# Leaving out TensorE products on constants between the stages of a mixture and deformable-convolution kernel

## The edit

The function `keep_warm` and its nine calls, 49 products in all (98 MATMUL instructions in the trace), are left out. Every wait and every other instruction keeps its place.

```diff
--- before.py
+++ after.py
@@ -741,12 +741,6 @@
         def _(pe):
             mm, lnw, g2, g8 = pe.matmul, cst[:, C_LN:C_LN + P], cst[:, C_G2:C_G2 + P], cst[:, C_G8:C_G8 + P]
 
-            def keep_warm(b, n):
-
-
-                for _ in range(n):
-                    mm(bank[b][0:CB, 0:P], c1w[:, 0, 0, :], c1w[:, 0, :, :].rearrange("p k c -> p (k c)"), start=True, stop=True)
-
             def raw_conv(t):
 
                 if t == 0:
@@ -774,8 +768,6 @@
 
                 if l == 0:
                     pe.wait_ge(ld_cst, 16)
-                else:
-                    keep_warm(5, 4)
                 pe.wait_ge(pool_ready, l + 1)
                 for k in range(KD):
                     ins = mm(bank[4][:, 0:B], lnw, pool[:, k, :], start=k == 0, stop=k == KD - 1)
@@ -896,14 +886,12 @@
                 mixture(l)
 
 
-            keep_warm(5, 2)
             pe.wait_ge(ffn_ready, NL)
             for k in range(KD):
                 for h in range(2):
                     ins = mm(bank[0][h * CB:(h + 1) * CB, 0:HALF], c1w[:, 0, k, :], ffn[:, k, h * HALF:(h + 1) * HALF],
                              start=k == 0, stop=k == KD - 1)
             ins.then_inc(c1f_done, 1)
-            keep_warm(5, 8)
 
             def off_conv(w, b=3):
 
@@ -1043,7 +1031,6 @@
             products(0, [1])
             pe.wait_ge(g_ready[0], 1)
             off_conv(1)
-            keep_warm(5, 3)
             turn(0)
             pe.wait_ge(om_t_ready, 1)
             turn_ninth(0)
@@ -1095,17 +1082,14 @@
                     pe.wait_ge(g_ready[0], n + 2)
                     off_conv(v + 2)
             l6, l7 = TILES - 2, TILES - 1
-            keep_warm(4, 8)
             pe.wait_ge(LB.g_mu, TILES)
             var2(l7)
-            keep_warm(4, 8)
             pe.wait_ge(LB.z_c, 2 * l7)
             conv3(LB, l7, 0)
             var3(l6, 3)
             pe.wait_ge(LB.g_sd, TILES)
             mean3(l7)
             conv3(LB, l7, 1, 0)
-            keep_warm(4, 12)
             pe.wait_ge(LB.z_sd, l7)
             var3(l7, 3)
```

## What the kernel has to compute

```python
def mixture(x):                       # twice
    xn = layer_norm(x.mean(axis=(2, 3))) * gamma + beta
    combine = top-2 softmax of (xn @ wg.T + bg)            # 8 experts
    h = silu(einsum('bd,ehd->beh', xn, w1) + b1)           # hidden 1024
    f = einsum('bed,be->bd', einsum('beh,edh->bed', h, w2) + b2, combine)
    return x + f[:, :, None, None]

def block(x, norm):                   # twice: batch norm, then group norm
    out = relu(norm(conv1x1(x, w1)))                       # 256 -> 64 channels
    off_x, off_y, m = conv3x3(out, w_off) + b_off          # 27 channels
    out = deform_conv3x3(out, off_x, off_y, sigmoid(m), w2)  # bilinear samples
    out = relu(norm(out))
    return relu(norm(conv1x1(out, w3)) + x)                # 64 -> 256 channels
```

## Baseline

| | |
|---|---|
| time, median of 3 | 536.48 us (535.75 to 536.97) |
| profiled execution, its own time | 536.68 us |
| span of its trace | 534.1 us |
| mean granted clock of TensorE | 0.985 |
| busy: TensorE / its weight loads | 490.2 us (92%) / 364.2 us (68%) |
| busy: VectorE / ScalarE / GpSimd | 346.7 us (65%) / 355.1 us (66%) / 30.2 us (6%) |
| chain that ended last | PE 61%, DVE 15%, ACT 10%, issue 7% |
| granted clock 154 to 159 / 160 to 163 / 514 to 517 us | 1.00 / 0.50 / 1.00 |
| granted clock 520 to 521 / 521 to 522 / 522 to 534 us | 1.00 / 0.73 / 0.50 |

### Profiler output for the unedited kernel

How to read it: one execution, slowest core, us unless ns; L and a number is a source line. 1 busy time by engine, 2 the same in 40 slices (tenths; PEclk the granted TensorE clock), 3 DMA queues, 4 the chain that set the end, 5 groups by cost and what they waited for, 6 DMA issues and landing times.

```text
span 534.1 us, 17891 instructions
## 1 busy us (share of the span) xinstructions
PE 490.2 (92%) x7824; PEld 364.2 (68%) x7824; DVE 346.7 (65%) x558; ACT 355.1 (66%) x661; POOL 30.2 (6%) x51
## 2 busy tenths in 40 slices
PE   3799999999989899999999999999999999989870
PEld 1289999999967666766767667667677675666550
DVE  5851003410129676777677767667979999999886
ACT  1252333533237878978787788868877888787766
POOL 0000000000000000000000000000010311303340
PEclk9999999999998999999999999999999999999995
DMA  8999996755000000000000000000000202112125
GB/s 338 414 421 417 328 407 264 269 214 226 1 2 4 4 3 1 4 3 2 2 2 3 3 2 4 2 3 2 3 4 1 82 4 80 44 41 80 40 84 194
DMA packets 12267, 53.45 MB, mean 100 GB/s; under 512 B 1176, under 2 KB 1432, under 8 KB 8096
## 3 DMA queue, kind: packets, MB, share of 16 engines
q1 hardware_dynamic: 12048, 52.19, 25.3%
q10 hardware_dynamic: 144, 0.13, 0.1%
HBM read 43.93 MB, written 8.39 MB: 98 GB/s over the span
## 4 chain that ended last, share of the span: by engine, by line
PE 61%; DVE 15%; ACT 10%; issue 7%; DMA 3%; POOL 2%; SPq 1%; ACTq 0%; DVEq 0%; POOLq 0%
PE psum L826 9%; PE psum L839 9%; PE psum L995 7%; PE psum L945 7%; PE psum L971 7%; PE psum L923 5%; PE psum L1004 4%; PE psum L766 4%; ACT g_sb L535 4%; DVE st L1291 3%; DMA x<-in_x 3%; DVE arena L1384 2%; PE psum L810 1%; PE psum L862 1%; SPq L320 1%
## 5 line engine op out<-in xcount | busy, mean ns | idle before, releaser
L995 PEld LDWEIGHTS psum<-s_src,g_sb 128*64 128x64 f32 x2560 | 79.8, 138 | 31.4 <-issue 22.6
L1291 DVE TENSOR_TENSOR st<-arena 128x576 f32<-128x576 f32 x128 | 90.7, 750 | 0.8
L995 PE MATMUL psum<-s_src,g_sb 128*64 128x64 f32 x2560 | 88.7, 224 | 0.0
L971 PE MATMUL psum<-c2w,out 64*64 64x320 f32 x1024 | 85.7, 445 | 1.5 <-DVE arena L1372 1.5
L535 ACT ACTIVATE g_sb<-psum 128x640 f32<-128x640 f32 x128 | 83.3, 708 | 1.5 <-PE psum L971 1.4
L527 ACT ACTIVATE s_src<-psum 128x1152 f32<-128x1152 f32 x64 | 72.0, 1125 | 10.0 <-PE psum L950 9.9
L945 PEld LDWEIGHTS psum<-cst,st 128*128 128x128 f32 x512 | 55.0, 141 | 26.6 <-issue 22.3
L449 ACT ACTIVATE s_src<-psum,cst 128x128 f32<-128x128 f32 x112 | 31.7, 367 | 59.4 <-PE psum L826 59.4
L945 PE MATMUL psum<-cst,st 128*128 128x128 f32 x512 | 70.3, 279 | 1.0 <-issue 0.8
L826 PE MATMUL psum<-st,arena 128*128 128x128 f32 x448 | 52.5, 276 | 0.0
L826 PEld LDWEIGHTS psum<-st,arena 128*128 128x128 f32 x448 | 52.0, 192 | 0.7 <-issue 0.2
(11 more groups left out here) (170 smaller groups left out, 628.0 us busy)
## 6 DMA issues: line engine op xcount, KB each, us to landing
arena<-in_w SPq DMA_DIRECT2D x32, 1024.0 KB, 11.8
x<-in_x SPq DMA_DIRECT2D x16, 512.0 KB, 9.9
out_y<-x SPq DMA_DIRECT2D x15, 512.0 KB, 3.1
c2w<-in_c2w SPq DMA_DIRECT2D x1, 640.0 KB
cst<-in_consts SPq DMA_DIRECT2D x1, 547.0 KB, 16.0
out_y<-x SPq DMA_DIRECT2D x2, 256.0 KB, 2.6
offw<-in_offw SPq DMA_DIRECT2D x2, 144.0 KB
c3w<-in_c3w SPq DMA_DIRECT2D x2, 128.0 KB
```

The source lines that it names most:

```text
L971: ins = mm(bank[(3, 6)[i] + h][tap * CB:(tap + 1) * CB, 0:GW], out1[r, c:c + PIX], c2w[r, l, tap, :], start=True, stop=True)
L995: ins = mm(bank[5][h * CB:(h + 1) * CB, c:c + PIX], g_sb[:, n % 2, i, h, j * CB:(j + 1) * CB], s_src[:, n % 2, chunk, i * PIX:(i + 1) * PI ...
L1291: dv.tensor_tensor(st[:, 2 * (n % 2) + h, :].rearrange("p (k a b) -> p k a b", k=TAPS, a=IMG_H), spread(hats[:, w % 4, h, q, 1], 3, full), ...
```

## On the chip

Change in run time: +0.43%.

Without the 49 products the kernel takes 538.9 us (median of 12; 536.92 us before, also 12), a ratio of 1.0043 with a 95% interval of 1.0031 to 1.0055: slower by about 2.3 us (0.0043 x 536.9); the two medians are 2.0 us apart.

The account below looks back on a forecast made before the run. TensorE was taken as the limit from 165 to about 500 us, with none of the 49 products there. The sum 536.5 - 0.6 + 1.6 + 0.5 = 538.0 us was rounded down for slack to 537.8 us, range 535.9 to 539.4 us.

Parts of the forecast that it names:

- 0.6 us given back by the products that stood in the way: Groups at 88.47 and 152.25 us: some 0.45 us and at most 0.1 to 0.2 us come back; other groups give nothing.
- 1.6 us lost in the drain: After 508 us: idle TensorE drops to 1.2 GHz; conv3, var3, mean3 lose 1.0 to 1.9 us, second conv3 some 0.3.
- 0.5 us lost at the start of the convolution stage: Near 155 us: a longer stretch at the low clock adds about 0.5 us.
- a convolution that the kernel before had run at both clocks: Offset convolution near 160 us: 3.05 us for 144 products, 1.89 for 133 at full clock, 1.5 times as long each.
- the second `conv3` of the drain: In the drain: no longer hidden and run at 1.2 GHz, it adds some 0.3 us.
- The first gain: At 88.47 us: first group delays the layer norm's mean, 1.02 us on the chain; some 0.45 us come back.
- The group at 152 us: At 152.25 us: takes 1.74 us but ends with the work it overlaps; at most 0.1 to 0.2 us come back.
- the rival that the forecast named: After 155.93 us: the 2.10 us instruction-supply stall may fall hidden, the 160 us clock dip goes; 535.2 us; chance of faster 0.13.

## Review

### Why the time rose as forecast, and which steps of the forecast failed

The forecast was 537.8 us, slower by 1.3 us; measured were 538.9 us and a ratio of 1.0043, about 2.3 us, inside the range of 535.9 to 539.4 us and on the side that was forecast. The sum had three terms: 0.6 us given back by the products that stood in the way, 1.6 us lost in the drain, 0.5 us lost at the start of the convolution stage. The first two were right within 0.2 us or so, the third had the wrong sign, and the total owes its place in the range in part to luck.

**The main cause is the half clock in the drain, and it was forecast.** After the last step of the loop TensorE only answers short requests of the group norms, and without the constant products it stands idle for 2.15 us before 509.8 us and for 3.09 us before 513.5 us. The granted clock falls from 1.00 to 0.50 between 508 and 510 us, from the 2.4 GHz level to that of 1.2 GHz, and the convolution `conv3` and the small products `var3` and `mean3` behind it take 2.08, 0.57 and 0.84 us on the chain where they took 1.13, 0.34 and 0.45. With `var2` before them (0.58 for 0.37 us), and nothing further lost behind them, the drain is 1.77 us longer. With the drain's 28 products alone left out the kernel measured a ratio of 1.0034 (1.0021 to 1.0046), 1.8 us, and with them alone kept 1.0018 (1.000 to 1.0037). The forecast had 1.6 us, priced from a convolution that the kernel before had run at both clocks; two of its parts were off and nearly made up for each other. It added 0.3 us for the second `conv3` of the drain, which did run at half clock (2.08 us for 1.13) but stayed off the chain and cost 0.01 us; and it left out `var2`, 0.21 us. The Trainium skill, "TensorE: Matmul & The Clock Gate", Part 1, says that the throttled clock is the default and that activity releases it; this trace agrees, with 1.00 up to 508 us, while TensorE is busy, and 0.50 from 510 us on, after the 2.15 us in which it is not.

**The first gain was forecast to within its size.** At the turn of the two mixtures, by the forecast, the first group of constant products held a small product back by 0.45 us. From the last products of the first mixture to the first expert of the second, 6.99 us became 6.56: 0.43 us. The group at 152 us, ahead of the convolution stage, was to give back 0.1 to 0.2 us and gave 0.02: from the end of the mixtures to the first offset convolution it is 2.76 us before and 2.74 after.

**The step that failed is the start of the convolution stage**, where a longer stretch at half clock was to cost 0.5 us. The stretch moved, from 160 to 154 us, and did not grow (some 3.4 us by the windows of either trace), and the profiled execution gained 1.3 us there. Before, the first offset convolution ran 1.89 us, stood 2.10 us with nothing to wait for, and ran 0.39 us more; after, it ran 3.37 us without a stall, and the second one ran at full clock. Half of the rival that the forecast named did happen: the stall, a delay of instruction supply, fell where it doesn't show; but the dip of the clock did not go with it. That these stalls are instruction supply is shown: all 43 of 0.2 us or more in the eight traces stand a multiple of 256 instructions apart, to within one, and end 1.2 to 1.6 us after a 16384 byte packet of the instruction queue. What the forecast did not follow through is that shortening the stream moves all the later stalls as well: a new one of 1.53 us stood in an offset convolution at 366.6 us, and the lead of about 2.2 us just before it was 0.4 us a few microseconds later. At the beginning of the drain the profiled execution was 0.36 us ahead, where the terms of the forecast put it 0.1 us ahead: that these agree is luck, as a gain of 1.3 us was forecast as a loss of 0.5, and then mostly lost again to later stalls.

**What the forecast lacked is that the front costs time in some executions only.** In the profiled execution the front had won 0.36 us by the beginning of the drain, and yet with only the front's 21 products left out the time is 1.0018 of before. Its executions lie from 535.9 to 540.1 us, the longer the lower their mean clock (0.987 or more to 0.979). By an estimate from these, a mean lower by 0.008 over 535 us is some 8.6 us more at half clock, which can cost up to 4.3 us, about as much as the executions are apart (4.2 us). Two causes were caught in the traces, each in one execution: with the 21 products moved to the start of the kernel the clock fell at the turn of the mixtures and the first expert took 5.16 us instead of 3.57; with only the 8 products there left out, a stall of 1.95 us in an offset convolution at 411 us was followed by seven microseconds at half clock, and the execution fell 4.1 us behind. The second of these comes from the place and length of a stall, not from the idle time at the turn of the mixtures: the clock stayed at 1.00 there. How often each happens, and so how the front's share divides between them, stays open; one trace was taken of each kernel. Leaving out the 13 products between the mixtures and the loop alone changed nothing that can be measured (1.0004, 0.9993 to 1.0015), and leaving out the 8 at the turn of the mixtures alone cost more (1.0042, 1.0027 to 1.0057) than leaving out all 21 (1.0018, 1.000 to 1.0037). So in front the loss is not a sum of what each group is worth; that moved stalls make the difference fits this, but isn't shown.

The two shares, 1.0034 for the drain and 1.0018 for the front, add up to 1.0052, and the whole change measured 1.0043 (1.0031 to 1.0055), so these two do agree within their intervals.

### What to carry to other kernels

Constant products pay where a chain of short steps on other engines is answered by TensorE and the answers are long enough to be felt: here 28 of them save 1.8 us in the drain. They delayed nothing there, as TensorE still stood idle for 0.26, 1.20 and 2.40 us behind the three groups. How many of the 28 are needed is open: with the last 12 left out the ratio was 1.0014 (0.9999 to 1.0029). Look for the granted clock in the windows, then for the products on the chain inside the half-clock stretch; a group with little of TensorE's work behind it on the chain can save little. Behind those last 12 stands only the last `var3`, 0.62 us at half clock and 0.38 us at full clock; it ran at half clock in the kernel before in spite of them, and at full clock in three other traces with them. And when instructions are added or removed ahead of a stretch of many tiny products, compare the stalls marked "issue" in both traces, and more than one execution of each kernel, before giving the edit itself the credit or the blame.

### What the runs showed of the hardware

The stalls in which TensorE waits for nothing that the profile shows keep to a place in its instruction stream. Leaving out 16 MATMULs and their weight loads ahead moved the first of them by 16 MATMULs, leaving out 20 moved it by 20, and adding 6 moved it 6 forward. All 43 of 0.2 us or more in the eight traces stand at places that are a multiple of 256 recorded TensorE instructions apart, to within one. They were up to 2.1 us long. Those of 1.5 us or more stood inside the offset convolution, whose MATMULs follow each other within about 14 ns (1.89 us for 133), with one exception, in the kernel that leaves out only the drain's products:

```profile
456.87 0.93 PE L945 MATMUL psum<-cst,st 128*128 128x128 f32 x7 [1.51 <-issue]
```

The length varies from one execution to the next: 2.10, 1.59 and 1.77 us at one and the same place. It goes with the end of a packet on the instruction queue: each of the 43 stalls ended 1.2 to 1.6 us after one, and at this place the packets took 1.44, 0.93 and 1.24 us. The Trainium skill, "Runtime: NRT & Kernel Launch", Instruction fetch mechanics, says that instructions are refilled in blocks of 16 KiB or 256 instructions, and that crossing a block costs little as the fetch is mostly hidden. The traces agree on the block: the stalls are multiples of 256 instructions apart, and the packets have 16384 bytes each (62 packets of 1.02 MB in all on the page of the changed kernel). On the cost the measurement decides, and it is not always hidden here: of the block boundaries in a trace four to six cost 0.2 us or more each.

A stall of 1.6 to 2.1 us was followed by the half clock in some executions and not in all. After the 2.10 us at 156 us the kernel before ran at 0.50 from 160 to 163 us, and after 1.77 us at the same place the kernel without the third group of the drain ran at 0.50 from 160 to 162 us, while after the 1.59 us of the kernel without the drain's products the clock stayed at 1.00.
